# Second layer's attention: keys and values of four groups made ahead and kept, value products in array halves, two steps from fetch to output

## The chip, the cores and the metric
One core of one Trainium2 chip runs the whole program. Its engines work side by side and wait for each other through semaphores: PE (TensorE) does matrix products and transposes, DVE (VectorE) reads what PE left in PSUM and does reductions and additions, ACT (ScalarE) does functions and copies, POOL (GpSimd) starts the gathers of rows, SP (SyncE) starts plain DMAs. The metric is the device time of one execution in microseconds.

## The reference, cut to what matters
Four layers, each an attention-like mixer and a feed-forward part, over 64 sequences of 64 tokens with 128 channels. The part that is changed is the second layer's mixer. It first needs the result of the first layer's mixture of experts (two expert rows a token, gathered and added with their gates):

```
x = x + _L0_ffn_ref(...)                      # rows of two experts, gated
queries = _layernorm(x) @ Wq.T + bq
keys = content_embeddings @ Wk.T + bk
values = content_embeddings @ Wv.T + bv
scores = einsum('bqc,bkc->bqk', queries, keys) / sqrt(128)
attn = softmax(scores)
attended = einsum('bqk,bkc->bqc', attn, values)
x = x + (_layernorm(x) + attended) @ Wo.T + bo
```

There is one head, and a sequence attends only within its own 64 keys. `content_embeddings` does not depend on x.

## The kernel before, in words
Tokens lie in 32 tiles of 128 (two sequences each); four tiles make a group, so there are eight groups (`NG`) of 512 tokens, eight sequences (`NB`) each. All matrices are fp32; a product or a weight load shows as two records in the trace.

`attention` writes out each engine's program by hand, and each program is a loop over steps n; `pipelined` writes them as straight code but for one short loop in the middle. Nothing schedules: the order in the text is the order on the engine. In a step n of the kernel before

- POOL fetches the 8 x 128 expert rows of group n+4 (`Results.fetch`, L1154, eight gathers of 128 rows), with the row numbers copied by DVE into `where` first (`stage`, L1125);
- DVE adds the gated rows of group n+2 to the residual (`Results.add`, L1136), makes its layer norm's statistics (L1282 to L1290) and normalises it (L1310, L1315);
- PE turns the normalised rows of group n+1 (L1368) and makes its queries (L1390);
- PE makes keys (L1347) and values (L1352) of group n from `cT`, the context, which SP loads one group ahead (L1209);
- scores of group n-1 (L1340), softmax on DVE and ACT (L1274, L1278, L1233, L1298 to L1302) and its transpose (L1384);
- value products of group n-2 (L1361), the sum with xn and bias (L1307), output products (L1373, L1377) and the addition to the residual (L1321).

A group thus passes from rows to output in five steps. ACT alternates between Sqrt (L1238) and Exp (L1233), each of which needs a table of functions loaded first. Values lie on 64 partitions, one sequence beside the other, and all eight value products use the same half of the array's rows. ACT's queue also starts the loads of the next mixture's expert weights (`load_experts`, L609, L610).

The class `Fetched` (L148), which the fourth layer's attention uses before and after, gathers with the row numbers in `slot_back` directly into a ring of 8 tiles, and `add(v, pair)` adds the rows of two tiles (four instructions, L177).

Of the kernel before, what the change touches and what calls it, by code (L numbers as in the profile page):

```python
# [10 lines left out]
ALU = mybir.AluOpType  # L11
ACT = mybir.ActivationFunctionType
# [3 lines left out]
TOK = B * S  # L16
P = 128
# [1141 lines left out]
def attention(kit, tag, experts, ahead):  # L1159
# [5 lines left out]
    NB = GROUP // S  # L1165
    with ExitStack() as st:
# [6 lines left out]
        xn = [sb(f"xn{i}", [P, GT, C]) for i in range(2)]  # L1173
        xnT = sb("xnT", [C, TOK])
        QT, KT, V = ([sb(f"{n}{i}", shape) for i in range(2)] for n, shape in (("QT", [C, GROUP]), ("KT", [C, GROUP]), ("V", [S, NB * C])))
        Pm, mx, su, rs = sb("Pm", [P, PAIRS, S]), sb("mx", [P, PAIRS]), sb("su", [P, PAIRS]), sb("rs", [P, PAIRS])
        PT, aT = sb("PT", [S, GROUP]), sb("aT", [C, GROUP])
        p_x, p_q, p_k, p_st, p_a, p_y = (ps(n, [P, 512]) for n in ("p_x", "p_q", "p_k", "p_st", "p_a", "p_y"))
        p_v = ps("p_v", [P, 1024])
        kv_in, rest_in, dve, var_ready, std_ready, rstd_ready = (sem(n) for n in ("kv_in", "rest_in", "dve", "var_ready", "std_ready", "rstd_ready"))  # L1180
        ctx_in = [sem(f"ctx_in{i}") for i in range(2)]
        (xn_ready, xT_ps, xnT_ready, q_ps, k_ps, v_ps, qT_ready, kT_ready, v_ready, s_ps, mx_ready, d_ready, e_ready, sums, p_ready, t_ps,
         pT_ready, a_ps, a_ready, y_ps, y_added, bo_cleared) = (sem(n) for n in (
             "xn_ready xT_ps xnT_ready q_ps k_ps v_ps qT_ready kT_ready v_ready s_ps mx_ready d_ready e_ready sums p_ready t_ps "
             "pT_ready a_ps a_ready y_ps y_added bo_cleared").split())
        X = kit.X
        results = Results(kit, experts, sb, sem)
        block = st.enter_context(nc.Block())
        group, tiles = lambda n: bass.ds(n * GROUP, GROUP), lambda n: bass.ds(n * GT, GT)

        def run(engine, step):
            pipelined(engine, (-2, NG + 2), NG, step, 2, NG - 4)

        @block.sync
        def _(sp):
            for n in ("Wk", "Wv"):
                sp.dma_start(w[n][:, :], A[f"{tag}_{n}"]).then_inc(kv_in, 16)
            for n in ("Wq", "Wo"):
                sp.dma_start(w[n][:, :], A[f"{tag}_{n}"]).then_inc(rest_in, 16)
            for n in bias:  # L1200
                sp.dma_start(bias[n][:, :], A[f"{tag}_{n}"].rearrange("(c a) -> c a", a=1)).then_inc(rest_in, 16)
            sp.wait_ge(bo_cleared, 1)
            sp.dma_start(bo[0:1, :], A[f"{tag}_bo"].rearrange("(a c) -> a c", a=1)).then_inc(rest_in, 16)

            def step(n, s, live, after):
                if live(n + 1):
                    if after(n + 1, 2):
                        sp.wait_ge(v_ps, n)
                    sp.dma_start(cT[1 - s][:, :], A["ctxT"][:, group(n + 1)]).then_inc(ctx_in[1 - s], 16)  # L1209
            run(sp, step)  # L1210

        @block.gpsimd
        def _(pool):
            for g in range(2):
                results.fetch(pool, g, g, lambda i, k: i >= k)

            def step(n, s, live, after):
                if live(n + 4):
                    results.fetch(pool, n + 4, s, after)
            run(pool, step)  # L1220

        @block.scalar
        def _(act):
            act.wait_ge(rest_in, 96)
            LOADS = (0, 1, 4, 5, 6, 7)

            def step(n, s, live, after):
                t = 1 - s
                if isinstance(n, int) and n in LOADS:
                    load_experts(kit, act, ahead, LOADS.index(n), len(LOADS))  # L1230
                if live(n - 1):
                    act.wait_ge(d_ready, n)
# [1035 lines left out]
```

## Time and profile before

| what | us |
|---|---|
| median of 3 runs (range) | 1583.66 (1583.03 to 1585.53) |
| the profiled execution | 1585.6 |
| its span, first to last instruction | 1583.8 |
| PE, DVE, ACT, POOL busy in the span | 1194.6, 936.6, 722.0, 566.7 |
| first gather of the stage starts | 405.65 |
| last addition of the stage ends | 526.85 |

The span of the profiled execution is 1.8 us shorter than its time. The busy times are sums over stages with different limits, so the changed stage is to be read by itself. Its names begin with `L_xattn` (layers share a name in the trace, so a stage is told by its time and its line numbers).

### The profile page before, as it was taken

Reading aid. Unit: us, or ns where it says so; the run is one execution under the profiler, and the core shown is the slowest. Engines: PE = TensorE matmul, PEld = TensorE weight load, DVE = VectorE, ACT = ScalarE, POOL = GpSimd, SP = SyncE. Lnnn points to the kernel's source line nnn. Section 1 sums busy time; section 2 is a strip of 40 time slices with the busy share of each in tenths; the row PEclk is TensorE's granted clock in tenths of the full one; section 3 lists DMA queues with packets and bytes.
Section 4 is the critical chain, followed back from the end, with each engine's and each line's share of the span. In section 5 each row is a group of like instructions: output and inputs, shape, how many; then the busy total and the mean of one; then the engine's idle time right before and its main releaser. Section 6 shows DMA issues by size and latency. Waiting matters only on the chain. (4 is left out here: it accounts for less than half of the span.)

```text
span 1583.8 us, 33683 instructions
## 1 busy us (share of the span) xinstructions
PE 1194.6 (75%) x10495; PEld 937.5 (59%) x10499; DVE 936.6 (59%) x2901; ACT 722.0 (46%) x1400; POOL 566.7 (36%) x694
## 2 busy tenths in 40 slices
PE   4999856999279738999245884549997799942898
PEld 2666555999246628999123553539996466621454
DVE  2655456666376585666654454565665777648555
ACT  2555442666144405665144453405663455523355
POOL 2122113444572105443663033105443655113221
PEclk9999956999689658999677887559998799975899
DMA  4332011222245102223563410102223333110000
GB/s 111 74 93 69 8 54 28 70 70 64 74 139 202 56 1 58 69 69 63 124 122 73 162 30 3 54 1 68 68 70 87 79 68 68 14 43 0 11 20 23
DMA packets 151280, 101.26 MB, mean 64 GB/s; under 512 B 77569, under 2 KB 138370, under 8 KB 150722
## 3 DMA queue, kind: packets, MB, share of 16 engines
q1 hardware_dynamic: 135842, 63.10, 15.8%
q0 software_dynamic: 13312, 27.29, 7.5%
q10 hardware_dynamic: 2016, 9.47, 1.7%
q8 instruction: 61, 1.00, 0.3%
q14 instruction: 49, 0.40, 0.1%
HBM read 72.27 MB, written 23.86 MB: 61 GB/s over the span
## 5 line engine op out<-in xcount | busy, mean ns | idle before, releaser
L1032 POOL DMA_INDIRECT L_ffn_e_xin<-normed_rows,L_ffn_row_token x224 | 211.7, 945 | 362.4 <-PE L_ffn_e_p_x L1100 187.4
L1094 PE MATMUL L_ffn_e_p_h<-L_ffn_e_xT,L_ffn_e_w 128*128 128x128 f32 x1792 | 242.3, 280 | 0.0
L1069 DVE TENSOR_TENSOR L_ffn_e_hT<-L_ffn_e_p_h,L_ffn_w_b 128x512 f32<-128x512 f32 x224 | 155.0, 692 | 143.3 <-PE L_ffn_e_p_h L1094 142.9
L1106 PE MATMUL L_ffn_e_p_y<-L_ffn_w_w,L_ffn_e_hT 128*128 x1792 | 236.2, 275 | 0.0
L1094 PEld LDWEIGHTS L_ffn_e_p_h<-L_ffn_e_xT,L_ffn_e_w 128*128 128x128 f32 x1792 | 224.0, 196 | 0.0
L1106 PEld LDWEIGHTS L_ffn_e_p_y<-L_ffn_w_w,L_ffn_e_hT 128*128 128x128 f32 x1792 | 217.5, 192 | 0.1
L1056 ACT ACTIVATE L_ffn_e_hT<-L_ffn_e_hT 128x512 f32<-128x512 f32 x224 | 141.2, 631 | 164.1 <-DVE L_ffn_e_hT L1069 159.9
L1052 ACT ACTIVATE L_ffn_e_w<-L_ffn_w_w 128x512 f32 x224 | 137.4, 617 | 117.1 <-PEq L86 107.8
L1154 POOL DMA_INDIRECT L_xattn_rows<-expert_rows,L_xattn_where x128 | 125.8, 983 | 79.7 <-DVE L_xattn_where L1125 43.4
L395 DVE TENSOR_REDUCE L_xattn_mx<-L_xattn_p_s 128x16 f32<-128x1024 f32 x64 | 78.4, 1224 | 117.4 <-PE L_xattn_p_s L484 117.1
L2165 PE MATMUL L_ffn_m_p_h<-L_ffn_w1t,L_ffn_m_xs 128*128 128x512 f32 x192 | 89.4, 602 | 9.8 <-POOL L_ffn_m_xs L2095 9.7
L498 PEld LDWEIGHTS L_xattn_p_o<-L_xattn_V,L_xattn_PT 128*64 128x64 f32 x2048 | 65.2, 138 | 50.2 <-issue 49.4
L318 ACT ACTIVATE L_xattn_PT<-L_xattn_p_t 128x512 f32<-128x512 f32 x128 | 76.1, 594 | 30.0 <-PE L_xattn_p_t L511 29.9
L484 PE MATMUL L_xattn_p_s<-L_xattn_Km,L_xattn_QT 64*64 64x512 f32 x512 | 72.4, 636 | 12.6 <-DMA L_xattn_Km<-L_xattn_KT 6.6
L1080 DVE TENSOR_TENSOR L_ffn_e_y<-L_ffn_e_p_y,L_ffn_w_b 128x128 f32<-128x128 f32 x224 | 64.8, 290 | 28.8 <-PE L_ffn_e_p_y L1106 15.5
L287 POOL TENSOR_TENSOR residual<-residual,L_xattn_ysb 128x128 f32<-128x128 f32 x64 | 29.3, 458 | 146.3 <-ACT L_xattn_ysb L312 146.3
L511 PE MATMUL L_xattn_p_t<-identity,L_xattn_D 128*128 128x128 f32 x512 | 77.6, 274 | 4.9 <-DVE L_xattn_D L401 3.6
L1100 PE MATMUL L_ffn_e_p_x<-identity,L_ffn_e_xin 128*128 128x128 f32 x224 | 63.1, 282 | 16.6 <-DMA L_ffn_e_xin<-normed_rows,L_ffn_row_token 16.6
L401 DVE TENSOR_TENSOR L_xattn_D<-L_xattn_p_s,L_xattn_mx 128x1024 f32<-128x1024 f32 x64 | 75.5, 1180 | 0.1
L511 PEld LDWEIGHTS L_xattn_p_t<-identity,L_xattn_D 128*128 128x128 f32 x512 | 59.9, 141 | 23.6 <-DVE L_xattn_D L401 13.5
L165 POOL DMA_INDIRECT L_xattn_rows<-expert_rows,slot_back x64 | 61.4, 960 | 33.3 <-issue 16.6
L498 PE MATMUL L_xattn_p_o<-L_xattn_V,L_xattn_PT 128*64 128x18 f32 x2048 | 72.0, 213 | 0.4
(319 smaller groups left out, 2169.9 us busy)
## 6 DMA issues: line engine op xcount, KB each, us to landing
expert_rows<-L_ffn_e_y SPq DMA_DIRECT2D x224, 64.0 KB, 1.5
L_xattn_cT<-in_ctxT_dram SPq DMA_DIRECT2D x48, 256.0 KB, 3.5
normed_rows<-L_ffn_r_xn SPq DMA_DIRECT2D x24, 256.0 KB
L_ffn_w_w<-in_L_ffn_w_dram ACTq DMA_DIRECT2D x8, 768.0 KB, 5.1
L_ffn_w_w<-in_L_ffn_w_dram SPq DMA_DIRECT2D x2, 2304.0 KB, 11.0
L_xattn_Km<-L_xattn_KT SPq DMA_DIRECT2D x256, 16.0 KB
L_ffn_w_w<-in_L_ffn_w_dram SPq DMA_DIRECT2D x8, 512.0 KB, 5.2
L_xattn_c<-in_ctx_dram SPq DMA_DIRECT2D x16, 256.0 KB
```

Source lines behind the costliest of these rows:

```text
L318: nc.scalar.activation(PT[:, h * 512:(h + 1) * 512], p_t[:, :], ACT.Exp, scale=SCALE).then_inc(pT_ready, 1)
L395: nc.vector.tensor_reduce(mx[:, j % 2, :], by_head(j), AX.X, ALU.max).then_inc(mx_ready, 1)
L498: ins = nc.tensor.matmul(p_o[b * S:(b + 1) * S, i * VW:(i + 1) * VW], PT[:, i * P + b * S:i * P + (b + 1) * S], V2[:, g % V_RING * NB + t ...
L511: ins = nc.tensor.transpose(p_t[:, i * P:(i + 1) * P], D[j % 2][:, (4 * h + i) * P:(4 * h + i + 1) * P], kit.ident[:, :])
L1032: nc.gpsimd.indirect_dma_start(out=xin[:, i % D, :], out_offset=None, in_=kit.normed[:, :], in_offset=bass.IndirectOffsetOnAxis(ap=r.row_t ...
L1052: nc.scalar.activation(w1[(s + 3) % D][:, :], kit.W1[:, bass.ds(expert[u], 1), :].squeeze(1), ACT.Copy).then_inc(w1_ready, 1)
L1056: nc.scalar.activation(hidden, hidden, ACT.Gelu).then_inc(g_ready, 1)
L1069: nc.vector.tensor_tensor(hT[s][:, :, :], p_h[s % 2][:, :].rearrange("p (k t) -> p k t", t=P), kit.B1[:, bass.ds(expert[u + 2], 1), :].squ ...
L1094: ins = nc.tensor.matmul(p_h[s % 2][:, k * P:(k + 1) * P], w1[s][:, k * P:(k + 1) * P], xT[:, s, :], start=True, stop=True)
L1106: ins = nc.tensor.matmul(p_y[s % 2][:, 0:C], hT[(s + 2) % D][:, k, :], kit.W2[:, bass.ds(expert[u], 1), k, :].squeeze(1), start=(k == 0), ...
L1154: self.nc.gpsimd.indirect_dma_start(out=self.rows[s][:, j, k, :], out_offset=None, in_=self.kit.expert_out[0:self.rows_there, :], in_offse ...
L2165: ins = nc.tensor.matmul(p_h[s][:, :], xs[s][:, k, :], w1t[:, k, :], start=False, stop=(k == TAPS - 1))
```

## The change
- `Results` gives way to `Fetched`: pairs of tiles, a ring of 8 tiles, no copy of the row numbers.
- Keys and values of groups 0 to 3 (`EARLY`) are made before the first step, and those of group n+4 at the end of step n. They are kept for all groups in `KT` and `V`; both are copied out of PSUM by ACT (before, DVE did the keys).
- Values lie on all 128 partitions, a sequence pair in the two halves, so PE's value and attended products alternate between halves of the array, with their results in two banks (`p_a`). Two full transposes take the place of four half ones for the softmax weights.
- Step n works on group n from its rows to its scores, and on group n-1 from its weights' division to the output. So a group needs two steps. All steps are straight code.
- The expert weights are started by SP, a sixth behind each of the first six queries; the order on every engine is new.

The three places that follow are one step each. First PE, the middle steps of the stage; in the kernel before a step is

```order
L1340 MATMUL L_xattn_p_st<-L_xattn_KT,L_xattn_QT 64x64 x8
L1347 MATMUL L_xattn_p_k<-L_xattn_cT,L_xattn_Wk 128x512
L1352 MATMUL L_xattn_p_v<-L_xattn_Wv,L_xattn_cT 64x128 x8
L1361 MATMUL L_xattn_p_a<-L_xattn_PT,L_xattn_V 128x64 x8
L1368 MATMUL L_xattn_p_x<-identity,L_xattn_xn 128x128 x4
L1373 MATMUL L_xattn_p_y<-L_xattn_bo,ones 128x512
L1377 MATMUL L_xattn_p_y<-L_xattn_Wo,L_xattn_aT 128x128 x4
L1384 MATMUL L_xattn_p_st<-identity,L_xattn_Pm 64x128 x4
L1390 MATMUL L_xattn_p_q<-L_xattn_xnT,L_xattn_Wq 128x512
```

and on the same engine in the changed kernel (steps 1 to 3; from step 4 on without the last two)

```order
L1382 MATMUL L_xattn_p_x<-identity,L_xattn_xn 128x128 x4
L1405 MATMUL L_xattn_p_t<-identity,L_xattn_Pm 128x128 x2
L1387 MATMUL L_xattn_p_x<-L_xattn_xnT,L_xattn_Wq 128x512
L1418 MATMUL L_xattn_p_a<-L_xattn_PT,L_xattn_V 128x64 x8
L1396 MATMUL L_xattn_p_s<-L_xattn_KT,L_xattn_QT 64x64 x8
L1427 MATMUL L_xattn_p_y<-L_xattn_bo,ones 128x512
L1433 MATMUL L_xattn_p_y<-L_xattn_Wo,L_xattn_aT 128x128 x4
L1366 MATMUL L_xattn_p_k<-L_xattn_cT,L_xattn_Wk 128x512
L1374 MATMUL L_xattn_p_v<-L_xattn_Wv,L_xattn_cT 64x128 x8
```

The row transposes, queries and scores of one group now stand in one step, and keys and values (of a group four ahead) behind the output products. Next DVE, from the division of the weights on; before:

```order
L1302 TENSOR_TENSOR L_xattn_Pm<-L_xattn_Pm,L_xattn_rs 128x256
L1307 SCALAR_TENSOR_TENSOR L_xattn_aT<-L_xattn_p_a,L_xattn_bv,L_xattn_xnT 128x512
L1310 RECIPROCAL L_xattn_rstd<-L_xattn_std 128x4
L1315 TENSOR_SCALAR L_xattn_xn<-residual,L_xattn_mv,L_xattn_rstd 128x128 x4
L1321 TENSOR_TENSOR residual<-residual,L_xattn_p_y 128x512
L1274 TENSOR_REDUCE L_xattn_mx<-L_xattn_p_st 128x4
L1278 TENSOR_TENSOR L_xattn_Pm<-L_xattn_p_st,L_xattn_mx 128x256
L1136 SCALAR_TENSOR_TENSOR residual<-L_xattn_rows,gate,residual 128x128 x8
```

and DVE in the changed kernel, from xn to the next group's statistics:

```order
L1308 TENSOR_SCALAR L_xattn_xn<-residual,L_xattn_mv,L_xattn_rstd 128x128 x4
L1321 TENSOR_REDUCE L_xattn_su<-L_xattn_Pm 128x4
L1323 RECIPROCAL L_xattn_rs<-L_xattn_su 128x4
L1325 TENSOR_TENSOR L_xattn_Pm<-L_xattn_Pm,L_xattn_rs 128x256
L177 SCALAR_TENSOR_TENSOR residual<-L_xattn_rows,gate,residual 128x128 x4
L1333 SCALAR_TENSOR_TENSOR L_xattn_aT<-L_xattn_p_a,L_xattn_bv,L_xattn_xnT 128x256 x2
L1313 TENSOR_REDUCE L_xattn_mx<-L_xattn_p_s 128x4
L1317 TENSOR_TENSOR L_xattn_Pm<-L_xattn_p_s,L_xattn_mx 128x256
L1339 TENSOR_TENSOR residual<-residual,L_xattn_p_y 128x512
L177 SCALAR_TENSOR_TENSOR residual<-L_xattn_rows,gate,residual 128x128 x4
L1290 BN_STATS L_xattn_stats<-residual 128x6 x4
```

The addition of the output (L1339) now stands ahead of the next group's statistics and xn, which PE's next step begins with. Last ACT, one step of the changed kernel that has keys and values in it:

```order
L1239 ACT_TABLE_LOAD
L1239 ACTIVATE L_xattn_std<-L_xattn_var 128x4
L1245 ACTIVATE L_xattn_xnT<-L_xattn_p_x 128x512
L1251 ACTIVATE L_xattn_PT<-L_xattn_p_t 128x256
L1257 ACTIVATE L_xattn_QT<-L_xattn_p_x,L_xattn_bq 128x512
L1261 ACT_TABLE_LOAD
L1261 ACTIVATE L_xattn_Pm<-L_xattn_Pm 128x256
L1229 ACTIVATE L_xattn_KT<-L_xattn_p_k,L_xattn_bk 128x512
L1233 ACTIVATE L_xattn_V<-L_xattn_p_v 128x512
```

The next step's table load for Sqrt stands behind the copies of keys and values. The diff, cut to its core:

```diff
@@ attention
-    NB = GROUP // S
+    NB, EARLY, PARTS = GROUP // S, 4, 6
...
-        results = Results(kit, experts, sb, sem)
+        results = Fetched(kit, experts, sb, sem)
...
+            for n in range(PARTS):
+                if EARLY + n < NG:
+                    context(EARLY + n)
+                sp.wait_ge(qT_ready, n + 1)
+                load_experts(kit, sp, ahead, n, PARTS)
@@ block.scalar
+            for g in range(EARLY):
+                keys(g)
+                values(g)
+            act.wait_ge(rest_in, 16 * 4)
+            for n in range(NG + 1):
+                if live(n):
+                    root(n)
+                    rows_turned(n)
                 if live(n - 1):
+                    weights_turned(n - 1)
...
+                    queries(n)
+                    exponential(n)
+                    if EARLY + n < NG:
+                        keys(EARLY + n)
+                        values(EARLY + n)
@@ block.vector
+            def attended(g):
+                v.wait_ge(a_ps, g + 1)
...
+                for i in range(2):
+                    turned = p_a[:, :].rearrange("p (r c) -> p r c", r=2)[:, :, i * P:(i + 1) * P]
+                    ins = nc.vector.scalar_tensor_tensor(in_pairs(aT, i), turned, bias["bv"][:, :], in_pairs(xnT[g % 2], i), ALU.add, ALU.add)
+                ins.then_inc(a_ready, 1)
...
+            results.add(v, 0)
+            v.wait_ge(rest_in, 16 * 4)
+            for n in range(NG + 1):
+                if live(n):
+                    results.add(v, 2 * n + 1)
+                    spread(n)
+                    normalise(n)
                 if live(n - 1):
+                    divide(n - 1)
+                if live(n + 1):
+                    results.add(v, 2 * n + 2)
+                if live(n - 1):
+                    attended(n - 1)
                 if live(n):
+                    subtract(n)
                 if live(n - 1):
+                    add_y(n - 1)
@@ block.tensor
+            def values(g):
+                if g >= 1:
+                    pe.wait_ge(v_ready, g)
+                for j in range(PAIRS):
+                    for e in range(2):
+                        r, b, at = j % 2, 2 * j + e, (j // 2 * 2 + e) * C
+                        ins = nc.tensor.matmul(p_v[r * S:(r + 1) * S, at:at + C], cT[g % 2][:, b * S:(b + 1) * S], w["Wv"][:, :], start=True, stop=True)
+                ins.then_inc(v_ps, 1)
...
+            def attend(g):
...
+                for i in range(2):
+                    for e in range(2):
+                        for r in range(2):
+                            half = slice(r * S, (r + 1) * S)
+                            at = r * 512 + i * P + e * S
+                            ins = nc.tensor.matmul(p_a[:, at:at + S], V[half, g, (2 * i + e) * C:(2 * i + e + 1) * C], PT[half, i * P + e * S:i * P + (e + 1) * S],
+                                                   start=True, stop=True)
+                ins.then_inc(a_ps, 1)
...
+            for n in range(NG + 1):
+                if live(n):
+                    turn_rows(n)
                 if live(n - 1):
+                    turn_weights(n - 1)
                 if live(n):
+                    queries(n)
                 if live(n - 1):
+                    attend(n - 1)
+                if live(n):
+                    scores(n)
+                if live(n - 1):
+                    output_bias(n - 1)
+                    output(n - 1)
+                if live(n) and EARLY + n < NG:
+                    keys(EARLY + n)
+                    values(EARLY + n)
```

## Rows read from the trace of the kernel before

**Rows 1.** Timeline, DVE and POOL at the stage's ends: start us, us, engine, line, operation, [idle before]
```profile
409.71 0.35 DVE L1136 SCALAR_TENSOR_TENSOR residual<-L_xattn_rows,gate,residual 128x128 f32<-128x128 f32 x1 [4.79 <-DMA L_xattn_bo<-in_L_xattn_bo_dram]
...
485.15 0.94 POOL L1154 DMA_INDIRECT L_xattn_rows<-expert_rows,L_xattn_where  x1 [0.30 <-issue]
...
526.16 0.69 DVE L1321 TENSOR_TENSOR residual<-residual,L_xattn_p_y 128x512 f32<-128x512 f32 x1 [1.25 <-PE L_xattn_p_y L1377]
```

**Rows 2.** Groups of instructions, POOL, stretch 404.6 to 527
```profile
L1154 POOL DMA_INDIRECT L_xattn_rows<-expert_rows,L_xattn_where x64 | 61.2, 957 | 36.0 <-issue 18.6 <-DVE L_xattn_where L1125 17.4
```

**Rows 3.** One step: length, busy us of PE, PEld, DVE, ACT, POOL; PEclk; DMA share, GB/s
```profile
466.30:476.75 10.45, 9.47 (x71) 6.78 (x71) 8.73 (x31) 5.85 (x8) 8.01 (x9) 1.00 0.29 83
```

**Rows 4.** Timeline, DVE and ACT, one instruction or run each
```profile
1348.70 1.25 DVE L177 SCALAR_TENSOR_TENSOR residual<-L_xattn_rows,gate,residual 128x128 f32<-128x128 f32 x4
...
1227.02 0.87 DVE L421 BATCH_NORM_STATS2 L_xattn_stats<-residual 128x6 f32<-128x128 f32 x4
...
1228.34 0.17 DVE L432 TENSOR_SCALAR L_xattn_var<-L_xattn_mv 128x4 f32<-128x4 f32 x1
...
421.69 0.20 ACT L1238 ACTIVATE L_xattn_std<-L_xattn_var 128x4 f32<-128x4 f32 x1
...
422.14 1.11 DVE L1315 TENSOR_SCALAR L_xattn_xn<-residual,L_xattn_mv,L_xattn_rstd 128x128 f32<-128x128 f32 x4
...
500.37 0.42 DVE L1298 TENSOR_REDUCE L_xattn_su<-L_xattn_Pm 128x4 f32<-128x256 f32 x1
...
501.04 0.43 DVE L1302 TENSOR_TENSOR L_xattn_Pm<-L_xattn_Pm,L_xattn_rs 128x256 f32<-128x256 f32 x1
...
508.24 0.42 DVE L1278 TENSOR_TENSOR L_xattn_Pm<-L_xattn_p_st,L_xattn_mx 128x256 f32<-128x256 f32 x1
...
448.59 1.28 ACT L1238 ACT_TABLE_LOAD   x1
...
504.33 0.58 ACT L1246 ACTIVATE L_xattn_xnT<-L_xattn_p_x 128x512 f32<-128x512 f32 x1
...
506.99 0.69 ACT L1254 ACTIVATE L_xattn_QT<-L_xattn_p_q,L_xattn_bq 128x512 f32<-128x512 f32 x1 [0.27 <-PE L_xattn_p_q L1390]
```

**Rows 5.** Timeline, PE at full clock
```profile
466.32 0.69 PE L1340 MATMUL L_xattn_p_st<-L_xattn_KT,L_xattn_QT 128*64 128x64 f32 x16
...
468.00 1.96 PE L1352 MATMUL L_xattn_p_v<-L_xattn_Wv,L_xattn_cT 128*64 128x128 f32 x16
469.89 2.00 PE L1361 MATMUL L_xattn_p_a<-L_xattn_PT,L_xattn_V 64*128 64x64 f32 x16
...
471.81 0.66 PE L1368 MATMUL L_xattn_p_x<-identity,L_xattn_xn 128*128 128x128 f32 x4
...
472.31 1.02 PE L1373 MATMUL L_xattn_p_y<-L_xattn_bo,ones 128*128 128x512 f32 x2
...
474.29 1.16 PE L1377 MATMUL L_xattn_p_y<-L_xattn_Wo,L_xattn_aT 128*128 128x128 f32 x8 [0.96 <-DVE L_xattn_aT L1307]
...
475.73 1.02 PE L1390 MATMUL L_xattn_p_q<-L_xattn_xnT,L_xattn_Wq 128*128 128x512 f32 x2
```

**Rows 6.** Timeline, PE's weight loads (PEld) in two layers
```profile
469.88 1.86 PEld L1361 LDWEIGHTS L_xattn_p_a<-L_xattn_PT,L_xattn_V 64*128 64x128 f32 x16 [0.17 <-issue]
...
1349.51 0.21 PEld L484 LDWEIGHTS L_xattn_p_s<-L_xattn_Km,L_xattn_QT 64*64 64x64 f32 x8 [0.17 <-issue]
```

**Rows 7.** The page's DMA issues: KB each, us to landing
```profile
L_xattn_cT<-in_ctxT_dram SPq DMA_DIRECT2D x48, 256.0 KB, 3.5
```

**Rows 8.** A pause of PE and a later stretch, columns as in Rows 3
```profile
451.30:453.90 2.60, 0.00 (x0) 0.00 (x0) 2.34 (x11) 1.59 (x3) 1.99 (x3) 1.00 0.85 259
455.30:458.50 3.20, 3.20 (x20) 1.45 (x19) 1.86 (x6) 2.92 (x4) 2.28 (x4) 0.50 0.16 42
```

**Rows 9.** Timeline, PE at half clock
```profile
443.89 2.08 PE L1390 MATMUL L_xattn_p_q<-L_xattn_xnT,L_xattn_Wq 128*128 128x512 f32 x2 [6.70 <-ACT L_xattn_xnT L1246]
445.90 1.12 PE L1340 MATMUL L_xattn_p_st<-L_xattn_KT,L_xattn_QT 128*64 128x64 f32 x16
```

More of the change, by code:

```diff
@@ L1198, in _ @@
             for n in ("Wq", "Wo"):
                 sp.dma_start(w[n][:, :], A[f"{tag}_{n}"]).then_inc(rest_in, 16)
-            for n in bias:
+            for n in ("bq", "bv"):
                 sp.dma_start(bias[n][:, :], A[f"{tag}_{n}"].rearrange("(c a) -> c a", a=1)).then_inc(rest_in, 16)
             sp.wait_ge(bo_cleared, 1)
[L1203 to L1209, printed above, removed]
@@ L1391, in _, with keys, values @@
-            run(pe, step)
+            def keys(g):
+                pe.wait_ge(ctx_in[g % 2], 16 * (g // 2 + 1))
+                if g >= 1:
+                    pe.wait_ge(kT_ready, g)
+                nc.tensor.matmul(p_k[:, :], w["Wk"][:, :], cT[g % 2][:, :], start=True, stop=True).then_inc(k_ps, 1)
+            def values(g):
+                if g >= 1:
+                    pe.wait_ge(v_ready, g)
[4 more added lines that the diff above has]
+                ins.then_inc(v_ps, 1)
@@ new lines, in turn_rows, with queries @@
+            def turn_rows(g):
+                pe.wait_ge(xn_ready, g + 1)
+                if g >= 1:
+                    pe.wait_ge(qT_ready, g)
+                for j in range(GT):
+                    ins = nc.tensor.transpose(p_x[:, j * P:(j + 1) * P], xn[:, j, :], kit.ident[:, :])
+                ins.then_inc(xT_ps, 1)
+            def queries(g):
+                pe.wait_ge(xnT_ready, g + 1)
+                nc.tensor.matmul(p_x[:, :], w["Wq"][:, :], xnT[g % 2][:, :], start=True, stop=True).then_inc(q_ps, 1)
@@ new lines, in scores @@
+            def scores(g):
+                pe.wait_ge(qT_ready, g + 1)
+                pe.wait_ge(kT_ready, g + 1)
+                if g >= 1:
+                    pe.wait_ge(d_ready, g)
+                for b in range(NB):
+                    e, j = b % 2, b // 2
+                    ins = nc.tensor.matmul(p_s[e * S:(e + 1) * S, j * S:(j + 1) * S], QT[:, b * S:(b + 1) * S],
+                                           KT[:, g * GROUP + b * S:g * GROUP + (b + 1) * S], start=True, stop=True)
+                ins.then_inc(s_ps, 1)
```

298 lines of the change are left out of this document (129 added, 169 removed).

## The prediction

> **What bounds the kernel now.** Only the second layer's attention changes, so I read that stage alone, first its two ends in the timeline. The first of 64 gather pairs of expert rows has landed when DVE makes its first addition at 409.71, the last gather is issued at 485.15 and the stage's last addition starts at 526.16 and ends at 526.85 [rows 1]. So the stage goes on for 40.8 us after the last 0.94 us gather is issued (526.85 less 486.09). The 64 gathers are busy for 61.2 us and idle for 36.0 [rows 2], of which 17 lie before the first one: 80 us, or 10.0 us for a group of eight. A step of the loop over groups takes 10.45 us (466.30 to 476.75, from one score product to the next), and in it PE is busy 9.47, DVE 8.73, ACT 5.85, and the granted clock is 1.00 [rows 3]. Gathers, PE and DVE are thus nearly level, because a step works on four different groups. The price is the tail: four steps remain when group 7's rows land.
>
> **What the change does to a step.** A step now works on two groups, n and n-1. The tail is shorter in steps, but inside a step nearly every operation waits for the one before it. I add that chain up, with S as the time at which DVE starts the step, durations from [rows 4] (DVE, ACT) and [rows 5] (PE at full clock), and handovers of 0.04 to 0.15 as those rows show them.
> - Addition of a pair (4 instructions) 1.25. Statistics to variance, 1227.02 to 1228.51, 1.49 and a handover 0.04. Square root 0.20 and 0.04 to reach it. Then 421.89 to 423.25 for the reciprocal and xn, 1.36. Sum: xn is there at S+4.38.
> - PE turns the rows, 0.15 and 0.66: 5.2. ACT copies them, 0.58: 5.8. In between PE turns the previous group's weights, which DVE divides in 1.10 (500.37 to 501.47) and has ready at 5.5; two full transposes for four half ones, about 0.35: PE is free at 6.0. Queries 1.02: 7.05. ACT's queries copy 0.69: 7.8.
> - The value products of group n-1 run beside that copy. They took 2.00 before. Their bound from below is where both array halves work at once: eight loads of 64x64 tiles in the other attention, alternating halves, took 0.21 us, whereas sixteen loads here, all in one half, took 1.86 [rows 6]. I take 1.1, with 2.0 as the other end: 8.05. Scores 0.69 less the overlap of issue: 8.6. The output bias 1.02, overlapping: 9.5. DVE's sum over p_a (two halves of 128x256, each 0.42 as the subtraction of that size, so 0.85) is done at 8.95 and the subtraction (0.88) at 9.85: both hidden. Output products 1.16, of which about 1.0 behind the bias: 10.5. Addition to the residual 0.69 [rows 1]: **S' = S+11.25**.
>
> A warm step is therefore 11.25 us against 10.45, and the gathers' 10.0 are no longer the bound. I cost these at nothing: the removed index copies (0.17 each, off the chain now), the biased key copy that leaves DVE for ACT (DVE has 2.5 us of waiting in the chain above), the wait on the gathers' ring of 8 tiles (its rows are wanted two steps later, 22 us, and take 5 us of issue), and the expert weights, which go from ACT's queue to SP's behind a wait on qT_ready: nothing but the context of group n+5, wanted one step later, queues behind them. If that cover were gone the context's landing (3.5 us [rows 7]) would show once per step.
>
> **Keys and values ahead.** In steps 0 to 3 PE makes keys and values of group n+4 after the output products: 1.02 and, by the old half-array row, up to 1.96 [rows 5]; I take 1.2 for the second, as its output halves now alternate. ACT copies both and only then loads the square root's table, 1.28 [rows 4]. That ends at S'+3.3 where the variance is there at S'+2.8: 0.5 us late in four steps, and 2.1 the first time, where PE is still at half clock (estimate). Nothing else is late, since DVE and PE wait for this root alone.
>
> **The clock.** This term decides the sign. Work that fed PE between the steps is gone: after the output products PE now waits for DVE's addition to the residual, pair addition, statistics, root and xn: 0.74+4.38+0.15 = 5.3 us of idleness in steps 5 to 7, and 5.3-2.2+0.5 = 3.6 where keys and values stand between. The trace shows what such pauses do: PE did nothing from 451.30 to 453.90 (2.6 us, clock 1.00), and in the next burst the clock was 0.50 from 455.30 to 458.50, with PE busy for all of that; in steady steps with pauses below 1 us it stays 1.00 [rows 3, 8]. 0.50 is 1.2 GHz of 2.4. At that level the queries took 2.08 for 1.02 and the scores 1.12 for 0.69 [rows 5, 9]. The stretch from 455.30 did half its work in 3.2 us and so lost 1.6; the queries and scores of [rows 9] lost 1.06 and 0.43, 1.5 together. In the changed kernel the value products stand between those two and would run slowly too (1.1 more), and the row transposes in front (some 0.5): 3.1. I take 2.5, between 1.5 and 3.1, for each of seven bursts (steps 1 to 7), 17.5 us, and 1.5 in the last half step. The Trainium skill ("TensorE: Matmul & The Clock Gate", section "HAM oscillation — how this bites in real kernels") says that a kernel whose matmul bursts are short and divided by waits starts every burst at the lower rate; the trace agrees with 0.50 after 2.6 us of pause. By that rule all eight bursts pay; if pauses cost nothing the sum below loses 19 us.
>
> **Start.** The weights and biases were there by 409.71 with eight transfers in front of the context [rows 1]; now five come first, so PE starts near 408.5. Two groups at 4.2 and 3.2 us, two more that wait for context buffers to come free, end near 422 (estimate); ACT's copies, the table and root 0 end at 423.9, xn 0 at 425.3. Transposes 0.9, copy 0.6, queries 2.1 at half clock, copy 0.7, scores 1.1, subtraction 0.9 and handovers 0.5: **step 1 starts at 432**.
>
> **Sum.** 432 + 7 steps of 11.25 (78.8) + late roots 2.1+3x0.5 (3.6) + clock 17.5 = 531.9 for the last half step. That is: division 1.1, transposes 0.35, copy 0.45, value products 1.1, sum 0.85, output products 1.16, addition 0.69 and handovers 0.4 = 6.1, with the clock's 1.5 7.6. End **539.5 against 526.85: +12.7 us**. The profiled execution took 1585.6, its span 1583.8, and the median of the three runs is 1583.66; so 1598.3 in a profiled execution and 1596.4 in the median. I write 1596.
>
> **The rivals.**
> - *Value products gain nothing from the halves* (2.0 warm, about 3 at half clock): 0.9 to 1.5 more in eight places, +10: 1606. For it: the loads, not the products, are what fills those 2.00 us (1.86 of loads), and there are as many. Against: the 0.21 us for eight alternating loads [rows 6]. The Trainium skill ("TensorEngine Tiling (Array Packing)", Key Properties) has tiles load and multiply in parallel; by it the forecast's 1.1 stands.
> - *The clock holds* (the other side): PE's pauses do not take it down, or it comes back at once. Then the 19 us go and the stage ends at 520.5, 6.3 sooner: 1577. Place: PE between output products and the next row transposes. The sign turns where the eight bursts cost 6.3 us together (19 less 12.7), 0.8 each. For it: pauses of 0.96 us left it at 1.00 [rows 5]; against it: 2.6 us did not [rows 8], and 5.3 is twice that.
> - *The chain is shorter than I add* and the gathers stay the bound: a step of 10.0 us, step 7 starts when the last rows land, near 488.5 (486.1 and an estimated 2.4), and the end is 488.5+11.3+6.1 = 506: 1563. Against it: 11.25 is made of measured durations with 1.3 us too much to be handovers.
> - *The terms cancel*: a clock cost of about 0.8 us a burst with the shorter tail, 1584.
>
> **How the numbers follow.** Forecast 0.50 (own range 1589 to 1602, from 1.5 to 3.1 us a burst), halves useless 0.22, clock holds 0.13, gathers bound 0.05, cancel 0.10. About 0.2% is what a measurement here can tell: 3 us. Slower by more: 0.50+0.22 and some of the last, 0.75; the same 0.07; faster 0.18. For 8 in 10 I leave out the gathers' case, half of the warm one below 1577 and the top of the second: 1577 to 1608.
>
> **What would show it.** After: step to step (subtraction to subtraction) 13 to 15 us; the clock at 0.50 at the start of each burst; PE idle 5.3 us in late steps before the row transposes, ended by DVE's xn; sixteen records of the value products in 1.1 us; POOL's gathers done by 485 with DVE never waiting for rows after step 1; the stage's last addition near 539. The prediction is wrong if the clock stays at 1.00, or if late steps take under 11 us.

## The result, and the profile after

| | kernel before | kernel after |
|---|---|---|
| median of 4 runs (lowest to highest) | 1583.74 us (1583.03 to 1585.53) | 1597.35 us (1594.62 to 1598.06) |
| profiled execution, span | 1585.6, 1583.8 us | 1597.95, 1596.1 us |
| mean granted clock | 0.844 | 0.830 |
| the stage: first instruction of DVE to the end of its last addition | 404.67 to 526.85: 122.2 us | 401.09 to 543.97: 142.9 us |

The ratio is 1.0081, with a 95% interval from 1.0064 to 1.0099: slower by 0.8%. I had foretold 1596 us.

First the timeline of DVE at the stage's ends, which answers to [rows 1]. L1339 is the addition to the residual, L177 the addition of the experts' rows. Steps 1 to 7 work on two groups each, the last half step only on group 7, from its weights' division to the output. A late step is one that has no keys and values in it and no root that waits for them (steps 5 to 7). A burst is what PE does between two pauses for xn.

```profile
401.09 0.17 DVE L1341 MEMSET L_xattn_bo<- 128x128 f32 x1 [2.65 <-PEq L86]
...
427.46 1.25 DVE L177 SCALAR_TENSOR_TENSOR residual<-L_xattn_rows,gate,residual 128x128 f32<-128x128 f32 x4
...
543.28 0.69 DVE L1339 TENSOR_TENSOR residual<-residual,L_xattn_p_y 128x512 f32<-128x512 f32 x1 [2.43 <-PE L_xattn_p_y L1433]
```

Step 1 starts at 427.46, 26.4 us after the stage begins, and the last half step at 535.62. So seven steps take 108.2 us, 15.5 each, and the last half step 8.35. The gathers no longer bind: in the groups of instructions of the stage (columns as in [rows 2]) they now wait 15.6 us for a free tile of their ring, and the last one is issued at 494.43.

```profile
L165 POOL DMA_INDIRECT L_xattn_rows<-expert_rows,slot_back x64 | 60.8, 950 | 49.3 <-issue 17.4 <-POOLq L86 16.4 <-DVE residual L177 15.6
```

What binds is a loop through PE, ACT and DVE at half clock. The timeline of PE from one burst to the next but one (the view ends in the middle of its last line):

```profile
484.85 1.11 PE L1418 MATMUL L_xattn_p_a<-L_xattn_PT,L_xattn_V 64*128 64x64 f32 x16
485.89 0.69 PE L1396 MATMUL L_xattn_p_s<-L_xattn_KT,L_xattn_QT 128*64 128x64 f32 x16
486.51 1.12 PE L1427 MATMUL L_xattn_p_y<-L_xattn_bo,ones 128*128 128x512 f32 x2
487.47 1.05 PE L1433 MATMUL L_xattn_p_y<-L_xattn_Wo,L_xattn_aT 128*128 128x128 f32 x8
493.60 1.12 PE L1382 MATMUL L_xattn_p_x<-identity,L_xattn_xn 128*128 128x128 f32 x4 [5.08 <-DVE L_xattn_xn L1308]
494.60 0.69 PE L1405 MATMUL L_xattn_p_t<-identity,L_xattn_Pm 128*128 128x128 f32 x2
495.40 2.08 PE L1387 MATMUL L_xattn_p_x<-L_xattn_xnT,L_xattn_Wq 128*128 128x512 f32 x2
497.41 1.97 PE L1418 MATMUL L_xattn_p_a<-L_xattn_PT,L_xattn_V 64*128 64x64 f32 x16
499.31 1.12 PE L1396 MATMUL L_xattn_p_s<-L_xattn_KT,L_xattn_QT 128*64 128x64 f32 x16
500.36 2.08 PE L1427 MATMUL L_xattn_p_y<-L_xattn_bo,ones 128*128 128x512 f32 x2
502.23 1.92 PE L1433 MATMUL L_xattn_p_y<-L_xattn_Wo,L_xattn_aT 128*128 128x128 f32 x8
509.23 0.69 PE L1382 MATMUL L_xattn_p_x<-identity,L_xattn_xn 128*128 128x128 f32 x2 [5.08 <-DVE L_xattn_xn L1308]
```

The value products (L1418) take 1.11 us in the first burst and 1.97 in the second: the same instructions, with the clock at 1.00 and at 0.50. Between these bursts PE waits 5.08 us for xn. Three stretches of the windows view (columns as in [rows 3]) show the clock: 13.2 us at 0.50 with PE busy for 10.4 of them, 13.3 more at 0.50, and then 1.00, but in a stretch in which PE does nearly nothing. Not all bursts are as slow: in the one that starts at 481.20 the clock came back after some 3 us of work.

```profile
491.50:504.70 13.20, 10.43 (x50) 6.68 (x50) 6.01 (x22) 4.83 (x7) 2.96 (x4) 0.50 0.49 156
504.70:518.00 13.30, 8.66 (x43) 5.21 (x44) 7.82 (x30) 4.09 (x7) 0.00 (x0) 0.50 0.17 69
519.00:522.00 3.00, 0.36 (x4) 0.16 (x2) 2.54 (x9) 0.00 (x0) 0.00 (x0) 1.00 0.00 0
```

DVE's side of the same step, whose start is 489.17. xn ends at 493.54, and from there DVE waits for half-clock products, 3.71 and 2.82 us:

```profile
489.17 1.26 DVE L177 SCALAR_TENSOR_TENSOR residual<-L_xattn_rows,gate,residual 128x128 f32<-128x128 f32 x4
...
492.43 1.11 DVE L1308 TENSOR_SCALAR L_xattn_xn<-residual,L_xattn_mv,L_xattn_rstd 128x128 f32<-128x128 f32 x4
...
499.43 0.87 DVE L1333 SCALAR_TENSOR_TENSOR L_xattn_aT<-L_xattn_p_a,L_xattn_bv,L_xattn_xnT 128x256 f32<-128x256 f32 x2 [3.71 <-PE L_xattn_p_a L1418]
...
504.18 0.69 DVE L1339 TENSOR_TENSOR residual<-residual,L_xattn_p_y 128x512 f32<-128x512 f32 x1 [2.82 <-PE L_xattn_p_y L1433]
```

### The profile page after: what moved, and what is told of

It is laid out like the page before. It is cut to its first block and busy times, and to the rows that moved or that the text cites. A ratio compares the mean times of both kernels' runs of the same rounds, so it can differ in the third digit from the quotient of the medians.

```text
span 1596.1 us, 33602 instructions
## 1 busy us (share of the span) xinstructions
PE 1206.9 (76%) x10482; PEld 939.5 (59%) x10483; DVE 931.2 (58%) x2893; ACT 729.2 (46%) x1412; POOL 566.9 (36%) x694
## 5 line engine op out<-in xcount | busy, mean ns | idle before, releaser
L165 POOL DMA_INDIRECT L_xattn_rows<-expert_rows,slot_back x128 | 122.3, 955 | 82.2 <-issue 33.3
L1154 POOL DMA_INDIRECT L_xattn_rows<-expert_rows,L_xattn_where x64 | 64.2, 1003 | 41.0 <-DVE L_xattn_where L1125 23.0
L1100 PE MATMUL L_ffn_e_p_x<-identity,L_ffn_e_xin 128*128 128x128 f32 x224 | 62.9, 281 | 16.6 <-DMA L_ffn_e_xin<-normed_rows,L_ffn_row_token 16.6
L511 PEld LDWEIGHTS L_xattn_p_t<-identity,L_xattn_D 128*128 128x128 f32 x512 | 60.3, 142 | 23.4 <-DVE L_xattn_D L401 13.2
```

The costliest lines, as they stand in the source:

```text
L165: self.nc.gpsimd.indirect_dma_start(out=self.rows[:, slot, k, :], out_offset=None, in_=self.kit.expert_out[0:self.rows_there, :], in_offse ...
L511: ins = nc.tensor.transpose(p_t[:, i * P:(i + 1) * P], D[j % 2][:, (4 * h + i) * P:(4 * h + i + 1) * P], kit.ident[:, :])
```

## The experiments

Each ratio compares runs on one chip. Where two changed kernels are compared in microseconds, their runs may be from different chips, on which the kernel before took 1581.9 to 1583.7 us; so I also give the length of the stage in the trace, measured as in the first table. The theory: a step's dependencies add up to 11.25 us at full clock, and PE's pauses for xn take the clock down, which costs the rest. The rival: the chain itself makes the step, and the clock only follows.

**1. PE's pauses filled.**

```diff
+            def fill(k):
+                for _ in range(k):
+                    nc.tensor.matmul(p_t[:, 2 * P:4 * P], kit.ident[:, :], KT[:, 0:2 * P], start=True, stop=True)
...
+            fill(5)
             for n in range(NG + 1):
...
+                if live(n):
+                    fill(5 if EARLY + n < NG else 9)
```

> The changed kernel with filler matmuls (identity times 256 columns of the kept keys, written to an unused half of a bank that nobody reads) in PE's queue where it otherwise pauses for xn: 5 ahead of step 0, 5 at the end of the steps with keys and values, 9 at the end of the others. Nothing waits for them but what follows in PE's queue. Clock theory (the pauses of 3.6 and 5.1 us take the clock to 0.50 and cost about 4 us a burst): the granted clock stays at 1.00 from step 1 on, a step takes 11.2 to 11.8 us in place of 15.4, the stage is 26 to 31 us shorter, the kernel takes 1566 to 1572. Rival A (the chain of waits alone makes the step, the clock follows from it and costs little): a step stays above 14 us, the kernel 1594 to 1600. Rival B (the fillers themselves stand in the way of the rows' transposes): slower, above 1600.

1573.94 us (1572.57 to 1575.18), ratio to before 0.9946 [0.993, 0.9963]: 23.4 us faster than the changed kernel (21.4 by the two ratios to before), with more work on PE. Three steps in the windows view, each from one residual addition (L1339) to the next: with keys and values, one with a half-clock stretch, and a late one.

```profile
460.98:472.56 11.58, 10.03 (x79) 6.73 (x78) 8.24 (x31) 6.56 (x10) 8.84 (x10) 1.00 0.43 143
472.56:486.86 14.30, 12.77 (x69) 9.28 (x68) 8.34 (x31) 5.72 (x8) 8.38 (x9) 0.76 0.64 236
486.86:498.00 11.14, 9.61 (x69) 7.04 (x68) 8.23 (x30) 3.99 (x7) 0.00 (x0) 1.00 0.25 98
```

At full clock the steps are 11.58 and 11.14, where the same chain at half clock took 15.6. The stage took 115.7 us (401.97 to 517.70) for 142.9. The rival that the chain alone makes the step falls. The stage gave the 26 to 31 us foretold (27.2); the total missed its range of 1566 to 1572 by 2 us, and the clock, which I had expected to hold in every step, fell once.

**2 and 3. DVE's order, alone and with fillers.** Group n+1's pair addition, statistics and xn move ahead of group n-1's output addition.

```diff
                 if live(n):
-                    results.add(v, 2 * n + 1)
-                    spread(n)
-                    normalise(n)
...
                     subtract(n)
+                if live(n + 1):
+                    results.add(v, 2 * n + 3)
+                    spread(n + 1)
+                    normalise(n + 1)
```

> The changed kernel with one thing moved on DVE: pair addition, statistics and xn of group n+1 stand behind the subtraction of group n and ahead of the residual addition of group n-1, so that xn is there 3 to 4 us sooner for PE. The output's addition comes that much later, in DVE's queue. Chain theory (the step is the sum of the links between DVE, ACT and PE, with half-clock links among them): PE's pause before the row transposes falls from 5.1 to 2 to 4 us, a step takes 13.5 to 14.5 us, the kernel 1582 to 1591. If the pause becomes short enough for the clock to stay at 1.00: a step of 9.6 to 10.5 us and 1555 to 1565. Rival (the output addition and the weights' division, now later, take its place): no change, 1594 to 1600.

> Both edits together: the fillers of the first kernel and DVE's order of the second. If clock and chain are the two terms, as in the sum of the prediction, a step at full clock takes 9.6 to 10.6 us, the gathers (10.0 us a group) become its bound, and the kernel takes 1553 to 1563. If the chain matters only through the clock: the same as the fillers alone, within 3 us.

The order alone: 1588.5 us (1584.85 to 1593.9), ratio 1.0037 [1.0019, 1.0055]: 8.9 faster than the changed kernel, within the first forecast, and a stage of 130.6 us for 142.9. With fillers: 1572.14 (1563.97 to 1576.97), 0.9926 [0.9901, 0.9951], stage 113.1: 1.8 from fillers alone, inside the spread of its runs, so the outcome written for a chain that matters only through the clock. That reading would be wrong. The timeline of DVE in the third kernel shows what took the place of the pause:

```profile
461.86 0.17 DVE L1299 TENSOR_SCALAR L_xattn_var<-L_xattn_mv 128x4 f32<-128x4 f32 x1
464.30 0.18 DVE L1303 RECIPROCAL L_xattn_rstd<-L_xattn_std 128x4 f32<-128x4 f32 x1 [2.27 <-ACT L_xattn_std L1239]
```

The variance is there 2.3 us before its root: ACT copies keys and values and loads the table first. These steps took 12.0 us (441.55, 453.55, 465.55), a late one at full clock 9.99 (488.44 to 498.43). The step before it, also at 1.00, took 11.49: there the row transposes stood behind fillers that the half-clock burst had pushed back.

**4. No alternation between the halves**, on top of experiment 1.

```diff
-                for i in range(2):
-                    for e in range(2):
-                        for r in range(2):
+                for r in range(2):
+                    for i in range(2):
+                        for e in range(2):
...
-                        r, b, at = j % 2, 2 * j + e, (j // 2 * 2 + e) * C
+                        j_ = (0, 2, 1, 3)[j]
+                        r, b, at = j_ % 2, 2 * j_ + e, (j_ // 2 * 2 + e) * C
```

> The changed kernel with the fillers, so that the clock is mostly at 1.00, and with the order of the sixteen value products (and of those that make the values) turned so that as many as possible in a row use the same half of the array instead of alternating. The same products with the same operands; only their order differs. If it is the alternation that took the value products from 2.00 to 1.11 us: 1.9 to 2.0 us again at full clock, the step 0.8 to 0.9 us longer than the 11.2 to 11.6 with fillers alone, the kernel 5 to 9 us slower than that one: 1579 to 1583. Rival (the halves' loads are fast because of where they lie or because only half of the weights' rows is loaded, in any order): 1.1 us as before and 1571 to 1577.

1587.76 us (1580.61 to 1590.79), 13.8 slower than experiment 1 and outside both forecasts, with runs that lie 10 us apart; the stage took 128.5 us for 115.7. The timeline of PE:

```profile
451.99 1.60 PE L1419 MATMUL L_xattn_p_a<-L_xattn_PT,L_xattn_V 64*128 64x64 f32 x16
```

The value products took 1.60, not 1.9 to 2.0: without alternation, 0.49 of the 0.89 us gained are lost, and the rest remains with one change of half in the middle. What the rest comes from (that change, the results' two banks) was not tried. A step with keys and values took 12.52 us for 11.57, a late one 11.64 for 11.15, as the two sizes foretell. More of the 13.8 is a side effect: two half-clock bursts after step 1 where experiment 1 had one, and 4.8 us more up to the first residual addition.

**5. The kernel before once more.**

> The kernel before, unchanged, profiled once more. In the changed kernel's trace the stage starts 3.6 us earlier (401.09 for 404.67) and the stages behind it are about 4.8 us shorter. If that is variation from run to run, this profile shows the start of the stage and the third router more than 1.5 us away from 404.67 and 990.9; if it belongs to the program (its placement or its layout), they are within 0.5 us of the first profile.

The third router starts at 988.2 for 990.9 and the stage moved by 4.1 us (400.60 for 404.67), so both criteria for variation hold. The stage itself is 122.5 us long for 122.2, and the time from its last addition to the third router moved by 1.0 only (465.1 for 464.1). The code around the stage is the same in all kernels of this study. In all their traces but the first of before the start lies between 400.07 and 402.99, and the time to the third router between 459.8 and 466.5. So the 3.6 us at the start by which the changed kernel's trace is ahead of before's are within what one kernel shows. The 4.2 behind the stage are only of the size of the spread between kernels. The two traces compared lie at its two ends: what remains of the span without the stage is 1461.6 us in the first trace of before, 1453.2 in the changed kernel's, and 1455.1 to 1460.6 in the twelve others. As the changed kernel's four runs agree within 3.5 us, its short rest need not be chance; that stays open. The length of the stage is the surer measure of the change.

**6. The half-array products alone, in the pipeline of before.** As in the change, values lie in both halves, the weights are turned in two full transposes, and the value products alternate; the steps' order stays.

```diff
-        PT, aT = sb("PT", [S, GROUP]), sb("aT", [C, GROUP])
+        PT, aT = sb("PT", [P, 2 * P]), sb("aT", [C, GROUP])
...
-                        ins = nc.tensor.matmul(p_v[0:S, b * C:(b + 1) * C], cT[s][:, b * S:(b + 1) * S], w["Wv"][:, :], start=True, stop=True)
+                            ins = nc.tensor.matmul(p_v[r * S:(r + 1) * S, at:at + C], cT[s][:, b * S:(b + 1) * S], w["Wv"][:, :], start=True, stop=True)
```

> One part of the change alone, in the pipeline of before: the loop still works on four groups a step, keys and values are still made in their own step, but values lie in both halves of the array, the weights are turned in two full transposes, and the value products alternate between the halves. PE's 9.47 us a step should fall by 0.8 (values), 0.9 (value products) and 0.1 (transposes) to about 7.7. Theory: the gathers' 10.0 us a group bound the warm steps, so that the stage's end moves by the 0.45 us a step of the loop's four or so steps and by 1 to 2 us in the tail, 2 to 4 us in all: 1578 to 1581. Rival: PE's longer pauses take the clock to 0.50 in more steps, and the kernel is 0 to 10 us slower than before: 1582 to 1592.

1579.1 us (1574.3 to 1584.6), 0.9977 [0.9961, 0.9992]: 2.8 faster, as the theory has it. A step, to set beside [rows 3], and PE's pause at its end from the timeline:

```profile
472.34:482.62 10.28, 7.47 (x70) 4.82 (x69) 8.73 (x32) 5.23 (x8) 7.84 (x9) 1.00 0.68 236
...
481.42 1.16 PE L1389 MATMUL L_xattn_p_y<-L_xattn_Wo,L_xattn_aT 128*128 128x128 f32 x8 [2.81 <-DVE L_xattn_aT L1311]
```

PE loses 2.0 us of work a step and the step 0.17; 3.0 us come from the last four steps, 26.7 for 29.7, where the gathers are done. The clock stayed at 1.00 all the same, with a pause of 2.8 us in three steps running: so here that pause did not do what the changed kernel's 3.6 and 5.1 us did.

**7. All keys and values ahead** (EARLY = 8).

> The changed kernel with keys and values of all eight groups made ahead of the first step, instead of four. No step then has keys and values behind the output products: PE's pauses are 5.1 us in all steps, and the root is never late behind two ACT copies. They are made in a time in which the rows of the first group are on their way. Clock theory: the warm chain is 0.4 us a step shorter, but the clock comes back less often, with pauses of 5.1 instead of 3.6; the first step starts 6 to 9 us later (four more times some 3 us of keys and values, less what the rows' latency hides), and the four steps that have no keys and values behind them lose 0.5 to 1 us each: 1596 to 1604. Rival (keys and values in the steps are on the path): 1588 to 1594.

1611.38 us (1608.62 to 1614.39), 14 slower than with four, more than either forecast; the stage took 152.6 for 142.9, so 9.7 of the 14 are its own. Step 1 starts 37.0 us after the stage's start, 10.6 later than in the changed kernel, where I had given 6 to 9; the seven steps after it took 107.1 us for 108.2. So keys and values inside the steps cost the seven steps of the changed kernel 1.1 us together, and the ones ahead are on the path.

**8. Fillers in the kernel before**, in PE's pauses of its first steps.

```diff
+                if isinstance(n, int) and n == -2:
+                    fill(40)
...
+                    if isinstance(n, int) and n in (-1, 0, 1):
+                        fill(14 if n < 1 else 6)
```

> The kernel before with fillers of the same kind in PE's pauses of its first steps (forty of 128 columns ahead of the first row transposes, 14, 14 and 6 behind those of groups 0, 1 and 2; they write to the half of the values' bank that nobody reads). In the profile of before the clock is 0.50 until 430 and in two stretches up to 454.5, and the gathers bind these steps. Theory: the clock is at 1.00 there now and nothing is gained, as the gathers take their 10.0 us a group in any case: within 2 us of before. Rival (the gain of the fillers is not one of the changed pipeline, any version would have it): 3 to 8 us faster than before.

1584.78 us (1580.68 to 1588.84), ratio 1.0016 [1.0004, 1.0028]: no gain, 2.9 us more. The clock still fell four times before 454, in shorter stretches, and the gathers took as long as ever. The stage took 125.7 us for 122.5: in this trace the clock was also at 0.50 from 515.7 to 518.6 and from 522.6 to 525.7, in the last two steps, where before it stayed at 1.00; why is not known. The gain of experiment 1 is one of the changed pipeline.

**9, 10 and 12. ACT's root ahead of its copies.** DVE's order as in 2, and:

```diff
-                    root(n)
                     rows_turned(n)
...
                     exponential(n)
+                if live(n + 1):
+                    root(n + 1)
...
                         keys(EARLY + n)
                         values(EARLY + n)
```

The ninth has the fillers and two more between row and weight transposes, the tenth has none, the twelfth has 7 for 9 in late steps and none at the end of the last full step.

> Fillers and DVE's new order as in the third kernel, and two more edits: ACT takes the root of group n+1 ahead of its copies of keys and values (in the third kernel DVE waited 2.3 us for that root in each step with keys and values, and those steps took 12.0 us), and two fillers stand between the row transposes and the weight transposes. Theory: all steps come down to the gathers' 10.0 us or a little more (10.0 to 10.8), the clock stays at 1.00 in all or all but one burst, the stage is 3 to 7 us shorter than with the third kernel, and the kernel takes 1564 to 1570, faster than both kernels of the comparison. Rival (the late root was covered by other waits): 1570 to 1576.

> The changed kernel with DVE's new order and ACT's root first, and no fillers. If the order alone were enough to shorten PE's pauses so far that the clock stays at 1.00 (pauses of about 1 us or less), a step would take 10.0 to 10.8 us and the kernel 1566 to 1572. Theory: pauses of 2 to 4 us remain, the clock is 0.50 for some part of each burst, a step takes 11 to 12.5 us and the kernel 1578 to 1590, a little better than with DVE's order alone (1588.5).

> The ninth kernel (root first, fillers, DVE's order) with 7 fillers in place of 9 at the end of the late steps and none at the end of the last full step. In the ninth kernel PE was busy for 10.00 of 10.00 us in a late step, so the fillers bound it themselves, and 9 of them (4.05 us) stood ahead of the last weight transposes, where the last half step took 7.9 us for 6.1 in the prediction's sum. Theory: a late step about 0.5 us shorter, the last half step 6.1 to 6.8 us as long as the clock stays at 1.00: 1.5 to 3 us faster than the ninth kernel's 1564.5: 1561 to 1563. Rival (without fillers the clock falls in the last half step, which takes 7.5 to 8.4 us): 1564 to 1566.

| | us | ratio to before | stage in its trace |
|---|---|---|---|
| 9, root first, fillers | 1564.53 (1563.87 to 1565.06) | 0.9874 [0.9852, 0.9896] | 104.9 |
| 10, root first, no fillers | 1574.09 (1570.47 to 1578.17) | 0.9934 [0.9911, 0.9957] | 118.0 |
| 12, root first, fewer fillers | 1561.27 (1560.57 to 1564.87) | 0.986 [0.9824, 0.9896] | 103.2 |

So the order does pay once the root is not late: without fillers, 2 against 10, this one edit gives 14.4 us in the total and 12.6 in the stage. In the ninth kernel the clock is at 1.00 from 411 to 509.5, and a step with keys and values takes 10.32:

```profile
449.83:460.15 10.32, 10.32 (x84) 7.56 (x83) 8.28 (x32) 5.92 (x9) 7.88 (x9) 1.00 0.56 184
480.60:490.60 10.00, 10.00 (x74) 7.75 (x73) 8.24 (x32) 4.86 (x7) 0.91 (x1) 1.00 0.31 117
```

In the tenth, which does no idle work, a step takes 10.0 to 10.3 us or 12.2, with the clock, and the kernel is faster than I had foretold (1578 to 1590). PE had not paused for xn in the first of these steps and paused 1.57 us ahead of the second (last line, from the timeline of PE):

```profile
442.78:452.78 10.00, 7.62 (x71) 4.88 (x68) 8.15 (x32) 6.52 (x10) 7.56 (x9) 1.00 0.64 214
452.78:465.02 12.24, 11.16 (x56) 7.03 (x58) 8.25 (x32) 4.94 (x8) 9.49 (x10) 0.58 0.54 162
...
452.92 0.66 PE L1390 MATMUL L_xattn_p_x<-identity,L_xattn_xn 128*128 128x128 f32 x4 [1.57 <-DVE L_xattn_xn L1312]
```

One part of the twelfth's expectation fell: late steps still take 10.00 (470.05, 480.05, 490.05), as in the tenth without any filler, so the fillers did not bound them. Nor did the gathers: the last one is issued at 479.71 and takes 0.98 us, and the step from 480.05, which has almost none of it, is as long as the one before it. What is left is the loop of waits between PE, ACT and DVE, in its new order. The other part held. Nine fillers had stood ahead of the last weight transposes; without them the last half step, from 497.32, where DVE begins it, takes 6.06 us, where the sum has 6.1:

```profile
496.72 0.69 DVE L1343 TENSOR_TENSOR residual<-residual,L_xattn_p_y 128x512 f32<-128x512 f32 x1 [0.88 <-PE L_xattn_p_y L1441]
...
502.69 0.69 DVE L1343 TENSOR_TENSOR residual<-residual,L_xattn_p_y 128x512 f32<-128x512 f32 x1 [1.25 <-PE L_xattn_p_y L1441]
```

The twelfth is the fastest version made: 21 us faster than the kernel before, 36 than the one after. From the end of its last gather's issue, 480.69, to the end of the stage, 503.38, it needs 22.7 us, where the kernel before needed 40.8: the shorter tail is 18.1 of the 19.0 us by which its stage is shorter.

**11. Fewer than half the fillers of experiment 1** (2, 2 and 4 for 5, 5 and 9).

> The changed kernel with under half of the fillers of the first experiment (2 ahead of step 0 and in the steps with keys and values, 4 in the others, of 5, 5 and 9), so that PE's pauses are 2.5 to 3.5 us in place of 1.2 (with all fillers) and 5.1 or 3.6 (without). If the length of the pause decides, the clock falls as without fillers in most steps and the kernel takes 1588 to 1598. If PE's share of work over a longer stretch decides, it lies between: some steps at 1.00, 1578 to 1588.

1595.36 us (1591.95 to 1598.1), within the first forecast and only 2.0 less than without any (1597.35). The total hides something: in the trace the stage took 133.3 us, 9.6 less than in the changed kernel, which has the shortest rest of all (experiment 5). So these fillers gave about a third of what the full number gave the stage (27.2). In the timeline of PE the pause is still 2.5 us,

```profile
461.93 0.66 PE L1382 MATMUL L_xattn_p_x<-identity,L_xattn_xn 128*128 128x128 f32 x4 [2.51 <-DVE L_xattn_xn L1308]
```

and three steps in a row show the clock at 0.87, 0.77 and 0.69:

```profile
443.42:456.47 13.05, 10.20 (x73) 6.37 (x72) 8.23 (x31) 6.14 (x9) 9.75 (x11) 0.87 0.63 212
456.47:471.21 14.74, 11.89 (x73) 7.45 (x72) 8.33 (x30) 6.14 (x9) 9.48 (x10) 0.77 0.59 204
471.21:486.80 15.59, 12.74 (x73) 8.31 (x72) 8.34 (x31) 7.42 (x10) 7.54 (x8) 0.69 0.39 135
```

## Why the prediction was right, point by point

The total is within 1.4 us of the forecast, and that closeness is luck: two errors of some 8 us cancelled in it. The stage became 20.7 us longer where the sum said 12.7; outside the stage the profiled execution was 8 us shorter than I had reason to expect. Experiment 5 shows 4 us of that kind at the stage's start within one kernel (the first trace of before started this stage later than any other); the rest of it is not explained.

| term | foretold | measured |
|---|---|---|
| start of step 1 behind the stage's start | 27.3 | 26.4 |
| seven steps, late roots in them, at full clock | 82.4 | 79.7 (experiment 1: 426.88 to 509.75, less 3.2 for its half-clock burst) |
| clock, seven bursts | 17.5 | 28.5 (108.2 less 79.7), of which 1.6 is the first root, 2.0 late in the changed kernel and 0.4 in experiment 1, and belongs in the row above |
| last half step at full clock, and with the clock | 6.1, 7.6 | 6.06 (experiment 12), 8.35 |

- *The warm step of 11.25*: right. Late steps took 11.14 and 11.15 at full clock, steps whose root waits behind keys and values 11.57 for 11.75. xn is there at S+4.37 for S+4.38, and PE's pauses are 5.08 and 3.57 for 5.3 and 3.6.
- *Value products 1.1*: right at full clock, 1.11. They took 1.97 in seven of eight places, which ran at half clock: what the halves gave, the clock took back. The Trainium skill ("TensorEngine Tiling (Array Packing)", Key Properties) says that different tiles can load and multiply in parallel. The trace agrees, with 1.11 for 2.00, and experiment 4 adds that only about half of the gain hangs on alternation.
- *Clock 2.5 us a burst, bounds 1.5 to 3.1*: the mechanism was right, shown by experiment 1; the size was not. It was 3.8 a burst (26.9 for seven), above the upper bound. What failed is that I let the clock come back early. The lower bound is half of the 3.2 us of [rows 8], after which it came back in the kernel before; the upper one prices the row transposes, queries, value products and scores at half clock and nothing behind them. In the changed kernel the clock stayed at 0.50 for a whole burst of 10.4 us of work, once from 491.5 to 518.5, for nearly two bursts running, so the output bias (2.08 for 1.12) and the output products (1.92 for 1.05) were slow too. A full half-clock step took 15.6, 4.5 more than a late one at full clock; where the clock came back early in the burst it was 13.05 for 11.57 (the step from 476.12).
- *Gathers no bound*: right; DVE waits for no rows after step 1. That they would be done by 485 was not: they waited 15.6 us for free tiles and the last one was issued at 494.43, which held nothing up.
- *Steps of 13 to 15 us*, from subtraction to subtraction: low, like the clock's term; they took 13.7 to 16.6.
- *Root late by 0.5, the first by 2.1*: right in size (0.4 and once 1.0; 2.0). Its real weight was hidden: with DVE's order changed it came to 2.3 us a step and was the next bound.
- *Rivals*: "the clock holds" was made by hand in experiment 1: the stage then ended 6.5 us earlier than before's relative to its start, for 6.3 foretold, and the kernel took 1573.9 for 1577. That the 6.5 fits so well is partly chance: one burst of experiment 1 was slow, its last half step took 7.9 for 6.1 behind fillers, and step 1 came 2.4 us sooner than in the sum. "Halves useless" is excluded by the 1.11. "Gathers the bound, 10.0 a step, 1563": experiments 9 and 12 came to that time and that step, after two edits of order, but by another road, since the late steps took 10.00 with no gather left.

That the bigger step turned a pipeline of four groups into a chain of two is shown by the waits of DVE and PE for each other. That the tail is worth having is shown too: with the clock held and the root in time the changed pipeline beats the old one by 21 us, nearly all of it in the tail (experiment 12).

## What to carry to other kernels

A shorter pipeline with the same work leaves its slack in front of one engine; if that is TensorE, price a burst of this length (some 6 us at full clock) behind pauses of 3.6 to 5.1 us wholly at half clock (each product's own half-clock row), not for the first microseconds only: most of the seven were slow nearly to their end. When a reordering seems to give nothing, look at the row that waits in the new place before dropping it: here a 2.3 us wait for a root hid 8 us (experiment 3 against 9, which also has two more fillers) to 14 us (2 against 10). Filling a pause with idle products is a cheap test of what a clock costs, and where the chain can't be shortened a remedy, but leave it out ahead of the last, dependent step. And compare the stage in the traces, not only the totals: in experiment 11 the totals differ by 2 us and the stages by 9.6.

## What the runs showed of the hardware

- The granted clock after pauses: with 1.2 us (and 0.3) in a step it stayed at 1.00 from 411.5 to 479.5 us and then fell to 0.50 for 7 us (experiment 1); with 2.5 us it fell in each of the steps shown (experiment 11); with 5.1 us it was at 0.50 for nearly all of PE's work (the changed kernel). Even 1.57 us, with 0.94 behind it, were followed by 0.50 from 454.5 to 464 us (experiment 10). But 2.8 us in three steps running left it at 1.00 for 58 us, 456 to 514 (experiment 6). So the length of one pause alone does not foretell it; what else does stays open.
- Identical fp32 half-array products, sixteen records: 2.00 us in one half, 1.60 with one change of half, 1.11 alternating, all at full clock; each load's own duration is 0.19 us in all three.
- Half clock nearly doubles the products' time, in us at 1.00 and at 0.50: 1.11 and 1.97, 1.02 and 2.08, 1.05 and 1.92.
